# Fewer and larger placing transfers, and two PSUM banks that change places, in a fused adapter-and-attention kernel

## The chip, the cores and the metric

The kernel runs on one core of a Trainium2 chip. The metric is the device time of one execution in microseconds (us), from the first to the last instruction and what lies around it. The cores' engines are named as the profile names them: PE (TensorE, with PEld for its weight loads), DVE (VectorE), ACT (ScalarE), POOL (GpSimd) and SP (SyncE). Each runs its own instruction list in order, and they wait for one another on semaphores; SPq, ACTq and POOLq are the places in those lists where an engine issues a transfer.

## The reference

Three small layers with adapters are applied to a batch of 8 inputs `x` of 128 x 512, each added to the running sum, and then an attention layer:

```
x1 = x + (x W^T + b + 2 (x A[id]) B[id])
x2 = x1 + x1 W1[id]^T
x3 = x2 + (x2 B2[id]) A2[id]
q, k, v = x3 Wq^T, x3 Wk^T, x3 Wv^T        (32 query heads, 8 key heads, 128 wide)
q, k = rope(rmsnorm(q)), rope(rmsnorm(k))  (positions from the cache length)
k_all, v_all = 512 rows of the paged cache, then the 128 new rows
out = x3 + softmax(mask(q k_all^T * SCALE)) v_all Wo^T
```

Everything is in 32-bit floating point. The exact residual form of the small layers doesn't matter here; the change is in the attention.

## The kernel before, in words

The attention is cut into 64 units: one key head with its four query heads, for one of the 8 inputs. A unit has a score block of 128 queries x 640 keys per head. All engines run a loop over units, hand-scheduled as a software pipeline; in step n each engine works on unit n, on unit n + 1 (its projections and keys) and on units n - 1 and n - 2 (their values and output). PE's order in step n is written out in its own `step`:

```
score_pair(n, 0); project_queries(n + 1); score_pair(n, 1)
project_new_key(n + 1); turn_cached(n + 1); put_out(n - 2)
turn_rotated(n + 1); values(n - 1)
```

`score_pair` makes scores for two heads (lines 770 to 772, three products of high and low parts). `project_*` is line 870. `turn_cached` (line 891) transposes the 512 cached key rows into a PSUM bank; ACT then copies the high part out (`cached_high`, line 650) and DVE the low part (`cached_low`, line 1072, kt_lo). `values` (line 931) multiplies the transposed probabilities by the values, for heads 0 and 1 (pair 0) into bank ps_o0 and for heads 2 and 3 (pair 1) into bank ps_o1. `put_out` (lines 770 to 772 on ps_o) is the output projection, whose sum DVE adds to y (`add_out`, line 1162).

DVE's order in step n, after its head (`out_low(n - 2, 1)`), is: two `lowest` (line 1151), the weight cast, two `inverse`, the rotation of unit n + 1, two `lowest`, `turn_blocks(n, 0)` (line 1169), the variance and key rotation, `turn_blocks(n, 1)`, two `inverse`, `add_out(n - 2)`, `turn_blocks(n, 2)`, `turn_blocks(n, 3)`, `cached_low(n + 1)`, `rotated_low(n + 1)`, `gains(n + 1)`, `out_low(n - 1, 0)`, `set_mask(n + 1)`. ACT's order is: `out_high(n - 2, 1)`, `place_rest(n - 1)` (transfers), `exps`, `normalize`, squares, `exps`, `scale_key`, `normalize`, `cached_high(n + 1)`, `rotated_high(n + 1)`, `out_high(n - 1, 0)`.

Before `values`, the probabilities must be transposed. DVE transposes them in blocks of 32 x 32 (`turn_blocks`), and the blocks are put in their places through DRAM: SP writes the tile `blocks` to the DRAM tensor `blocks_placed` in two transfers of one head pair each (`send_blocks`, line 267; the first when two heads are turned, the second when four are), waits for both (line 378), and then four transfers bring it back into `prob_t`, 32 partitions each (`place_rows`, line 272), two issued by SP and two by ACT at the head of its next step. POOL gathers the cached rows with indirect transfers (line 505), k_raw for the keys and v_raw for the values; the values' tile is single, so its next gather waits until both pairs of `values` are done. SP also loads x_s and w_raw once per step.

In PSUM, bank ps_x holds only the transposed cached keys. Bank ps_o1 holds pair 1 of `values`, and then `put_out`'s sum; pair 1 therefore waits for `add_out` of the step (semaphore y_added).

Of the kernel before, what the change touches and what calls it, by code (L numbers as in the profile page):

```python
# [7 lines left out]
ALU = mybir.AluOpType  # L8
# [5 lines left out]
P = 128  # L14
# [34 lines left out]
def build(nc, x, x_t, ids0, ids1, ids2, table, lens, w0_t, bias0, lora_a, lora_b, w1_t, w2_b, w2_a,  # L49
          w_qkvo, q_norm, k_norm, k_rows, v_rows, inv_freq, row_in_table, ident_in, out):  # L50
    ctx = ExitStack()
    with ctx:
# [27 lines left out]
        v_row = sb("v_row", [P, 1], I32)  # L80
        blocks_dram = nc.dram_tensor("blocks_placed", [2 * NB, BLOCK, NB, CH * 2 * BLOCK], F32).ap()
        xt_dram = nc.dram_tensor("xt_split", [B, P, 2, HID], F32).ap()
# [113 lines left out]
        with ExitStack() as p2:  # L196
# [18 lines left out]
            prob = sb("prob", [P, GROUP, KEYS], scope=p2)  # L215
            blocks = sb("blocks", [P, 2, NB, CH, 2, BLOCK], scope=p2)
            prob_t = sb("prob_t", [P, NB * CH * GROUP * BLOCK], scope=p2)
# [43 lines left out]
            def turned_probs(c, pair):  # L261

                return prob_t[:, :].rearrange("p (t a c h q) -> p t h a c q", t=2, a=NB, c=CH, h=2)[:, pair, :, :, c, :]

            def send_blocks(issuer, pair):
# [4 lines left out]
            def place_rows(issuer, j):  # L270
# [11 lines left out]
            with nc.Block() as block:  # L282
                @block.sync
                def _(sp):
# [81 lines left out]
                    def place_blocks(n, first=False):  # L366

                        sp.wait_ge(blocks_turned, GROUP * n + 2)
                        sp.nop(nofuse=True)
                        if not first:  # L370
                            sp.wait_ge(pt_in, 16 * NB * n)
                            sp.nop(nofuse=True)
                        send_blocks(sp, 0)
                        sp.wait_ge(blocks_turned, GROUP * (n + 1))
                        sp.nop(nofuse=True)
# [188 lines left out]
                def _(act):  # L564
# [107 lines left out]

                    def cached_high(u, first=False):
# [3 lines left out]
                        copy(keys_of(kt_hi, u, 0, CACHE), ps_x[:, :]).then_inc(kc_hi_out, 1)  # L677

# [24 lines left out]

                    def place_rest(n, first=False):
                        act.wait_ge(blocks_out, 32 * (n + 1))
                        if not first:
                            act.wait_ge(pv_done, 2 * n)
                        for j in range(NB // 2, NB):
                            place_rows(act, j)

                    def step(n, last, head=True, out=True, first=False):
                        if head:
                            out_high(n - 2, 1, first=first)
                        if out:
                            place_rest(n - 1, first=not head)
# [12 lines left out]
                        normalize(n, 2)  # L728
                        normalize(n, 3)
                        if not last:  # L730
                            cached_high(n + 1, first=not out)
                            rotated_high(n + 1)
                        if out:
                            out_high(n - 1, 0, first=not head)
# [7 lines left out]
                    second_low_rank(B - 1)  # L742
                    cached_high(0, first=True)
                    scale_key(0)
# [9 lines left out]
                    out_high(UNITS - 2, 1)  # L754
                    place_rest(UNITS - 1)
                    out_high(UNITS - 1, 0)
# [3 lines left out]
                def _(pe):  # L760
# [125 lines left out]

                    def turn_cached(u):

                        pe.wait_ge(k_in, 16 * (u + 1))
                        for c in range(CCH):  # L890
                            mm = nc.tensor.transpose(ps_x[:, c * P:(c + 1) * P], k_raw[:, c * D:(c + 1) * D], ident[:, :])
                        mm.then_inc(kc_turned, 1)
# [25 lines left out]

                    def values(u, first=False):

                        pe.wait_ge(v_in, 16 * (u + 1))
                        pe.wait_ge(vn_moved, u + 1)
                        pe.wait_ge(pt_in, 16 * NB * (u + 1))
# [10 lines left out]

                    def put_out(u):

                        pe.wait_ge(ot_lo_out, 2 * u + 2)
                        for h in range(GROUP):
                            ot = ot_hi[:, h * P:(h + 1) * P], ot_lo[:, h * P:(h + 1) * P]
                            mm = three(ps_o1[:, :], ot, weight_rows(u, KT * WQKV + h * HID, HID), h == 0, h == GROUP - 1)  # L940
                        mm.then_inc(out_proj, 1)

                    def step(n, last, out=True, pv=True):
                        pe.wait_ge(qt_lo_out, n + 1)
# [5 lines left out]
                        if not last:  # L950
                            project_new_key(n + 1)
                            turn_cached(n + 1)
                        if out:
                            put_out(n - 2)
# [10 lines left out]
                    turn(ps_t2, x2[:, slot(B - 1), :], t2_done)  # L965
                    turn_cached(0)
                    layer_2_in(B // 2 - 1, 1)
# [6 lines left out]
                    step(1, False, out=False)  # L974
                    with pe.Fori(2, UNITS - 1) as n:
# [3 lines left out]
                    values(UNITS - 1)  # L979
                    put_out(UNITS - 1)  # L980

                @block.vector
                def _(dve):
# [148 lines left out]

                    def cached_low(u):
                        dve.wait_ge(kc_hi_out, u + 1)
                        rest(keys_of(kt_lo, u, 0, CACHE), ps_x[:, :], keys_of(kt_hi, u, 0, CACHE)).then_inc(kc_lo_out, 1)

# [22 lines left out]
                    def add_out(u):  # L1159
                        dve.wait_ge(out_proj, u + 1)  # L1160
                        yb = y[:, bass.ds(u & 7, 1), :].rearrange("p a c -> p (a c)")
                        nc.vector.tensor_tensor(yb, ps_o1[:, :], yb, ALU.add).then_inc(y_added, 1)  # L1162

                    def turn_blocks(n, h, first=False):

                        dve.wait_ge(prob_done, GROUP * n + h + 1)
                        if h == 0 and not first:
                            dve.wait_ge(blocks_out, 32 * n)
                        nc.vector.transpose(blocks[:, h // 2, :, :, h % 2, :].rearrange("p j c q -> p c j q"),  # L1169
                                            prob[:, h, :].rearrange("p (c j k) -> p c j k", c=CH, j=NB)).then_inc(blocks_turned, 1)  # L1170

                    def step(n, weights, last, head=True, out=True, first=False):
# [28 lines left out]
                        if not last:  # L1201
                            cached_low(n + 1)
                            rotated_low(n + 1)
# [17 lines left out]
                    gains(0)  # L1221
                    cached_low(0)
                    rotated_low(0)
# [85 lines left out]
```

## Time and profile before

| | |
|---|---|
| time, three runs | 1164.61, 1165.8, 1166.7 us; median 1165.8 us |
| the profiled execution | 1164.61 us; its span 1162.9 us |
| busy share of the span | PE 97%, PEld 84%, DVE 73%, ACT 59%, POOL 41% |
| moved by DMA | 277.30 MB, mean 238 GB/s |

The profile page divides the span into 40 equal slices. The first four hold the small layers, the others the 64 units at 15.86 us each. The timeline gives for each instruction its start and its duration; an "x8" behind it says that eight like ones were merged into one row, and "[0.91 <-PE ps_o L772]" that the engine sat idle 0.91 us before it and what ended that. "PEclk" is the granted clock of TensorE, 1.00 for the higher of its two levels (2.4 GHz) and 0.50 for the lower (1.2 GHz). The ends of matmuls are modelled, so the pace of PE is best read from the starts of successive ones.

### The profile page before, as it was taken

The page shows a single profiled execution, that of the slowest core. Times are in us where ns is not written, and L with a number is a line of the kernel's source. Part 1 is how long each engine was busy: PE and PEld are TensorE (multiplying, and loading weights), DVE is VectorE, ACT ScalarE, POOL GpSimd, SP SyncE. Part 2 cuts the span into 40 slices and gives each one's busy share as a digit, 9 for nine tenths or more (in the row PEclk, how much of TensorE's full clock was granted, in tenths as well). Part 3 has the DMA queues.
Part 4 walks back from the last instruction along what each step waited for, and adds up shares of the span by engine and source line. Part 5 has one row for each costly group of instructions (what it writes and reads, how often), then busy time and mean ns, then how long its engine had stood idle before and what let it go on. Part 6 is the DMA issues. An engine that isn't in the chain of part 4 may idle for free. (4 is left out here: it accounts for less than half of the span.)

```text
span 1162.9 us, 27332 instructions
## 1 busy us (share of the span) xinstructions
PE 1124.7 (97%) x6112; PEld 974.8 (84%) x6112; DVE 844.8 (73%) x2167; ACT 683.1 (59%) x1914; POOL 475.6 (41%) x570
## 2 busy tenths in 40 slices
PE   5999799999999999999999999999999999999996
PEld 3555688898988898988898988898988898988884
DVE  2334677877887877887877887877887877777772
ACT  2223466666666666666666666666666666666661
POOL 6852244443444443444443444443444443333320
PEclk9999799999999999999999999999999999999999
DMA  6673488787887787787787787787787788777774
GB/s 181 190 270 140 151 244 250 236 258 251 256 265 247 239 262 247 253 264 248 238 261 247 255 264 246 238 259 254 251 266 243 238 256 258 229 245 234 239 223 142
DMA packets 125672, 277.30 MB, mean 238 GB/s; under 512 B 13656, under 2 KB 79320, under 8 KB 124634
## 3 DMA queue, kind: packets, MB, share of 16 engines
q1 hardware_dynamic: 78536, 194.28, 47.7%
q10 hardware_dynamic: 35970, 46.15, 16.1%
q0 software_dynamic: 11152, 36.72, 11.4%
q14 instruction: 9, 0.07, 0.0%
q8 instruction: 5, 0.08, 0.0%
HBM read 186.92 MB, written 90.18 MB: 238 GB/s over the span
## 5 line engine op out<-in xcount | busy, mean ns | idle before, releaser
L697 ACT ACTIVATE prob<-prob,low 128x640 f32<-128x640 f32 x256 | 210.1, 826 | 133.0 <-DVE low L1151 133.0
L931 PE MATMUL ps_o<-prob_t,v_raw 128*128 128x256 f32 x1024 | 243.6, 381 | 6.5 <-DMA v_raw<-v_rows_dram,v_row 6.5
L1151 DVE CUSTOM_DVE_ANT_0 prob<-ps_s,mask,q_gain 128x640 f32<-128x640 f32 x256 | 215.6, 879 | 36.7 <-PE ps_s L772 36.7
L931 PEld LDWEIGHTS ps_o<-prob_t,v_raw 128*128 128x128 f32 x1024 | 190.4, 191 | 30.8 <-DMA v_raw<-v_rows_dram,v_row 7.3
L1169 DVE STREAM_TRANSPOSE blocks<-prob 128x640 f32<-128x640 f32 x256 | 207.1, 828 | 2.0 <-ACT prob L702 2.0
L702 ACT ACTIVATE prob<-prob,inv 128x640 f32<-128x640 f32 x256 | 196.7, 816 | 0.6 <-DVE inv L1157 0.6
L770 PE MATMUL ps_s<-kt_hi,qt_hi 128*128 (+1 forms) x512 | 172.1, 336 | 5.3 <-DVE kt_lo L1072 3.8
L870 PE MATMUL ps_q<-w_hi,x_s 128*128 (+1 forms) x512 | 173.0, 398 | 0.0
L772 PE MATMUL ps_s<-kt_hi,qt_lo 128*128 (+1 forms) x512 | 160.5, 314 | 0.0
L771 PE MATMUL ps_s<-kt_lo,qt_hi 128*128 (+1 forms) x512 | 160.3, 313 | 0.0
L650 ACT ACTIVATE ot_hi<-ps_o 128x256 fp32r<-128x256 f32 x128 | 49.1, 384 | 175.7 <-PE ps_o L931 175.7
L106 POOL TENSOR_TENSOR w_lo<-w_raw,w_hi 128x640 f32 (+1 forms) x64 | 100.6, 1572 | 99.2 <-DVE w_hi L100 97.9
L532 POOL COPY v_new<-v_next 128x128 f32 (+1 forms) x64 | 18.3, 286 | 277.9 <-PE ps_o L931 271.8
L521 POOL TENSOR_TENSOR rot<-rot_a,rot_b 128x512 f32<-128x512 f32 x64 | 83.3, 1301 | 91.1 <-DVE rot_b L1098 91.1
L870 PEld LDWEIGHTS ps_q<-w_hi,x_s 128*128 128x128 f32 x512 | 97.2, 190 | 21.1
L770 PE MATMUL ps_o<-w_hi,ot_hi 128*128 (+1 forms) x256 | 106.4, 415 | 1.9 <-DVE ot_lo L1072 1.9
L770 PEld LDWEIGHTS ps_s<-kt_hi,qt_hi 128*128 128x128 f32 x512 | 97.3, 190 | 10.8 <-DVE kt_lo L1072 4.4
L525 POOL TENSOR_TENSOR rstd<-var,neg_half 128x5 f32<-128x5 f32 x64 | 77.0, 1203 | 69.8 <-DVE var L1106 69.8
L870 PE MATMUL ps_q<-w_lo,x_s 128*128 (+1 forms) x256 | 101.8, 398 | 0.0
L771 PEld LDWEIGHTS ps_s<-kt_lo,qt_hi 128*128 128x128 f32 x512 | 97.4, 190 | 4.6
L870 PE MATMUL ps_kv<-w_hi,x_s 128*128 (+1 forms) x512 | 100.9, 281 | 0.0
L772 PE MATMUL ps_o<-w_hi,ot_lo 128*128 (+1 forms) x256 | 100.9, 394 | 0.0
(134 smaller groups left out, 2156.6 us busy)
## 6 DMA issues: line engine op xcount, KB each, us to landing
blocks_placed<-blocks SPq DMA_DIRECT2D x128, 640.0 KB, 3.6
prob_t<-blocks_placed ACTq DMA_DIRECT2D x128, 320.0 KB, 5.2
prob_t<-blocks_placed SPq DMA_DIRECT2D x128, 320.0 KB, 6.4
x_s<-xt_split SPq DMA_DIRECT2D x64, 512.0 KB, 3.7
w_raw<-w_qkvo_dram SPq DMA_DIRECT2D x55, 320.0 KB, 3.8
w<-w_t_dram SPq DMA_DIRECT2D x8, 1024.0 KB, 5.2
xt_split<-x3t ACTq DMA_DIRECT2D x8, 512.0 KB, 3.9
w_raw<-w_qkvo_dram POOLq DMA_DIRECT2D x9, 320.0 KB, 4.1
```

What stands on the lines that cost most here:

```text
L106: return nc.gpsimd.tensor_tensor(lo, raw, hi.bitcast(F32), ALU.subtract)
L521: nc.gpsimd.tensor_tensor(rot[:, 0:GROUP, :], rot_a[:, 0:GROUP, :], rot_b[:, 0:GROUP, :], ALU.add).then_inc(q_summed, 1)
L525: nc.gpsimd.tensor_tensor(rstd[:, :], var[:, :], neg_half[:, :], ALU.pow).then_inc(rstd_done, 1)
L697: nc.scalar.activation(prob[:, h, :], prob[:, h, :], ACT.Exp, bias=low[:, h:h + 1], scale=-1.0, accum_out=total[:, h:h + 1]).then_inc(exp_ ...
L702: nc.scalar.activation(prob[:, h, :], prob[:, h, :], ACT.Copy, scale=inv[:, h:h + 1]).then_inc(prob_done, 1)
L770: nc.tensor.matmul(dst, lh, rh, start=first, stop=False)
L771: nc.tensor.matmul(dst, lh, rl, start=False, stop=False)
L772: return nc.tensor.matmul(dst, ll, rh, start=False, stop=final)
L870: mm = nc.tensor.matmul(dst, x_s[:, int(i % 3 == 2), k * P:(k + 1) * P], w_rest if i % 3 == 1 else w, start=i == 0, stop=i == 3 * KT - 1)
L931: mm = nc.tensor.matmul(ps_o[pair][:, 0:PAIR], v, turned_probs(c, pair), start=c == 0, stop=c == CH - 1)
L1151: nc.vector.tensor_tensor_reduce(out=prob[:, h, :], in0=ps_s[:, score_slot(h):score_slot(h) + KEYS], in1=mask[:, :], scale=q_gain[:, h:h + ...
L1169: nc.vector.transpose(blocks[:, h // 2, :, :, h % 2, :].rearrange("p j c q -> p c j q"), prob[:, h, :].rearrange("p (c j k) -> p c j k", c ...
```

## The change

Transfers. `blocks` and `blocks_placed` get a layout in which all four heads lie side by side. The blocks are now sent in four transfers of 32 partitions each (`send_blocks(issuer, a)`), all of them once four heads are turned: two issued by SP and two by ACT (`send_half`, between `rotated_high` and `out_high(n - 1, 0)`). They come back in one transfer of all 128 partitions, issued by SP alone. ACT's `place_rest` at the head of its step is gone.

PSUM. `put_out` now sums in ps_x, and waits for `add_out` of the unit before. `turn_cached` of units 1 to 63 now writes ps_o1 (it waits for the second `out_low` of unit n - 2), and `cached_high` and `cached_low` read from it. Pair 1 of `values` still writes ps_o1; in place of y_added it waits for kc_lo_out, that is, for `cached_low(n + 1)` of the same step. No engine's other work changes its order.

```
-                issuer.dma_start(blocks_dram[pair * NB:(pair + 1) * NB, :, :, :].rearrange("a i j r -> (a i) (j r)"),
-                                 blocks[:, pair, :, :, :, :].rearrange("p j c h q -> p (j c h q)")).then_inc(blocks_out, 16)
-                issuer.dma_start(prob_t[j * BLOCK:(j + 1) * BLOCK, :].rearrange("p (a r) -> p a r", a=2 * NB),
-                                 blocks_dram[:, :, j, :].rearrange("a i r -> i a r")).then_inc(pt_in, 16)
+                issuer.dma_start(blocks_dram[:, :, a, :].rearrange("j i r -> i j r"),
+                                 blocks[a * BLOCK:(a + 1) * BLOCK, :, :, :, :].rearrange("p j c h q -> p j (c h q)")).then_inc(blocks_out, 16)
...
                     def place_blocks(n, first=False):
-                        sp.wait_ge(blocks_turned, GROUP * n + 2)
-                        send_blocks(sp, 0)
                         sp.wait_ge(blocks_turned, GROUP * (n + 1))
-                        send_blocks(sp, 1)
-                        sp.wait_ge(blocks_out, 32 * (n + 1))
+                        if not first:
+                            sp.wait_ge(pt_in, 16 * n)
+                        for a in range(NB // 2):
+                            send_blocks(sp, a)
+                        sp.wait_ge(blocks_out, 16 * NB * (n + 1))
                         if not first:
                             sp.wait_ge(pv_done, 2 * n)
-                        for j in range(NB // 2):
-                            place_rows(sp, j)
+                        sp.dma_start(prob_t[:, :], blocks_dram.rearrange("j i a r -> (j i) (a r)")).then_inc(pt_in, 16)
...
+                    def send_half(n, first=False):
+                        act.wait_ge(blocks_turned, GROUP * (n + 1))
+                        if not first:
+                            act.wait_ge(pt_in, 16 * n)
+                        for a in range(NB // 2, NB):
+                            send_blocks(act, a)
...
-                    def turn_cached(u):
+                    def turn_cached(u, bank, evicted=None):
+                        if evicted is not None:
+                            pe.wait_ge(ot_lo_out, evicted)
                         pe.wait_ge(k_in, 16 * (u + 1))
...
-                    def values(u, first=False):
+                    def values(u, cached, first=False):
                         for pair in (0, 1):
-                            if pair == 1 and not first:
-                                pe.wait_ge(y_added, u)
+                            if pair == 1:
+                                pe.wait_ge(kc_lo_out, cached)
...
-                    def put_out(u):
+                    def put_out(u, first=False):
+                        if not first:
+                            pe.wait_ge(y_added, u)
                         pe.wait_ge(ot_lo_out, 2 * u + 2)
-                            mm = three(ps_o1[:, :], ot, ...)
+                            mm = three(ps_x[:, :], ot, ...)
...
-                            values(n - 1, first=not out)
+                            values(n - 1, n + 1 if last else n + 2, first=not out)
```

## Rows read from the trace of the kernel before

**Rows 1.** The page: busy us of each engine, its share of the span, instructions.

```profile
PE 1124.7 (97%) x6112; PEld 974.8 (84%) x6112; DVE 844.8 (73%) x2167; ACT 683.1 (59%) x1914; POOL 475.6 (41%) x570
```

**Rows 2.** Stretches: length, busy us of PE, PEld, DVE, ACT, POOL, granted clock, DMA.

```profile
1126.00:1137.00 11.00, 7.50 (x41) 6.24 (x40) 7.93 (x19) 6.84 (x13) 1.45 (x3) 1.00 0.77 215
...
176.00:1121.00 945.00, 945.00 (x5306) 847.20 (x5305) 747.04 (x1962) 609.73 (x1734) 385.79 (x468) 1.00 0.79 250
...
140.40:143.20 2.80, 2.80 (x11) 2.80 (x12) 0.40 (x2) 0.00 (x0) 0.00 (x0) 0.50 0.55 226
586.75:589.55 2.80, 2.80 (x18) 2.64 (x17) 1.52 (x5) 0.38 (x1) 1.38 (x3) 1.00 0.27 108
```

**Rows 3.** Timeline of PE, DVE and ACT around `values` in one middle step.

```profile
582.47 0.69 DVE L1162 TENSOR_TENSOR y<-ps_o,y 128x512 f32 x1 [0.91 <-PE ps_o L772]
...
582.51 1.60 PEld L931 LDWEIGHTS ps_o<-prob_t,v_raw 128*128 128x128 f32 x8
...
583.07 1.56 DVE L1169 STREAM_TRANSPOSE blocks<-prob 128x640 f32<-128x640 f32 x2
...
584.56 0.65 DVE L1072 TENSOR_TENSOR kt_lo<-ps_x,kt_hi 128x512 f32 x1
584.57 1.70 PEld L931 LDWEIGHTS ps_o<-prob_t,v_raw 128*128 128x128 f32 x8
...
584.78 1.89 PE L931 MATMUL ps_o<-prob_t,v_raw 128*128 128x256 f32 x8
584.98 0.38 ACT L650 ACTIVATE ot_hi<-ps_o 128x256 fp32r<-128x256 f32 x1 [0.77 <-PE ps_o L931]
```

**Rows 4.** DVE's kt_lo operations, 172 to 1125 us (duration in ns), then step 1's timeline.

```profile
L1072 DVE TENSOR_TENSOR kt_lo<-ps_x,kt_hi x61: 650/652/655, 172.2 to 1123.8; 128x512 f32 x61
...
155.98 0.65 DVE L1072 TENSOR_TENSOR kt_lo<-ps_x,kt_hi 128x512 fp32r<-128x512 f32 x1
...
156.62 0.59 PE L931 MATMUL ps_o<-prob_t,v_raw 128*128 128x256 f32 x2
```

**Rows 5.** Timeline of the last `put_out`: PE starts again after waiting for DVE.

```profile
1156.13 0.42 DVE L1072 TENSOR_TENSOR ot_lo<-ps_o,ot_hi 128x256 fp32r<-128x256 f32 x1 [1.73 <-ACT ot_hi L650]
...
1156.95 0.39 PE L771 MATMUL ps_o<-w_lo,ot_hi 128*128 128x512 f32 x1
...
1157.18 0.40 PE L772 MATMUL ps_o<-w_hi,ot_lo 128*128 128x512 f32 x1
```

**Rows 6.** Transfers of the whole run: count, size, median us from issue to landing.

```profile
blocks_placed<-blocks SPq DMA_DIRECT2D x128, 640.0 KB, 3.6
...
prob_t<-blocks_placed SPq DMA_DIRECT2D x128, 320.0 KB, 6.4
...
v_raw<-v_rows_dram,v_row POOLq DMA_INDIRECT x64, 7.5
```

**Rows 7.** Rates: 598 to 600 us; ACT's queue, whole run; POOL's, 588.8 to 596.

```profile
DMA packets 255, 0.84 MB, mean 421 GB/s; under 512 B 26, under 2 KB 26, under 8 KB 255
...
q10 hardware_dynamic: 35970, 46.15, 16.1%
...
q0 software_dynamic: 80, 0.26, 11.2%
```

**Rows 8.** Timeline of transfer issues, from the middle step into the next.

```profile
584.72 0.33 SPq L267 DMA_DIRECT2D blocks_placed<-blocks  x1
...
588.59 0.97 POOL L505 DMA_INDIRECT v_raw<-v_rows_dram,v_row  x1 [0.77 <-POOL v_row L502]
588.66 0.85 ACTq L272 DMA_DIRECT2D prob_t<-blocks_placed  x2
```

**Rows 9.** Timeline of the last step: PE waits for the gathered values twice.

```profile
1136.41 1.99 PE L931 MATMUL ps_o<-prob_t,v_raw 128*128 128x256 f32 x8 [2.01 <-DMA v_raw<-v_rows_dram,v_row]
...
1137.04 0.32 SPq L267 DMA_DIRECT2D blocks_placed<-blocks  x1
...
1149.41 3.35 PE L931 MATMUL ps_o<-prob_t,v_raw 128*128 128x256 f32 x8 [4.46 <-DMA v_raw<-v_rows_dram,v_row]
```

More of the change, by code:

```diff
@@ L80, in build @@
         v_row = sb("v_row", [P, 1], I32)
-        blocks_dram = nc.dram_tensor("blocks_placed", [2 * NB, BLOCK, NB, CH * 2 * BLOCK], F32).ap()
+        blocks_dram = nc.dram_tensor("blocks_placed", [NB, BLOCK, NB, CH * GROUP * BLOCK], F32).ap()
         xt_dram = nc.dram_tensor("xt_split", [B, P, 2, HID], F32).ap()
@@ L215, in build @@
             prob = sb("prob", [P, GROUP, KEYS], scope=p2)
-            blocks = sb("blocks", [P, 2, NB, CH, 2, BLOCK], scope=p2)
+            blocks = sb("blocks", [P, NB, CH, GROUP, BLOCK], scope=p2)
             prob_t = sb("prob_t", [P, NB * CH * GROUP * BLOCK], scope=p2)
@@ L261, in turned_probs, with send_blocks @@
             def turned_probs(c, pair):
-                return prob_t[:, :].rearrange("p (t a c h q) -> p t h a c q", t=2, a=NB, c=CH, h=2)[:, pair, :, :, c, :]
-            def send_blocks(issuer, pair):
-                issuer.dma_start(blocks_dram[pair * NB:(pair + 1) * NB, :, :, :].rearrange("a i j r -> (a i) (j r)"),
-                                 blocks[:, pair, :, :, :, :].rearrange("p j c h q -> p (j c h q)")).then_inc(blocks_out, 16)
-            def place_rows(issuer, j):
-                issuer.dma_start(prob_t[j * BLOCK:(j + 1) * BLOCK, :].rearrange("p (a r) -> p a r", a=2 * NB),
-                                 blocks_dram[:, :, j, :].rearrange("a i r -> i a r")).then_inc(pt_in, 16)
+                return prob_t[:, :].rearrange("p (a c h q) -> p h a c q", a=NB, c=CH, h=GROUP)[:, 2 * pair:2 * pair + 2, :, c, :]
+            def send_blocks(issuer, a):
+                issuer.dma_start(blocks_dram[:, :, a, :].rearrange("j i r -> i j r"),
+                                 blocks[a * BLOCK:(a + 1) * BLOCK, :, :, :, :].rearrange("p j c h q -> p j (c h q)")).then_inc(blocks_out, 16)
             def next_value(u):
@@ L671, in scale_key, with cached_high @@
                         nc.scalar.activation(rot[:, GROUP, :], key_sum[:, :], ACT.Copy, scale=rstd[:, GROUP:GROUP + 1]).then_inc(key_scaled, 1)
-                    def cached_high(u, first=False):
+                    def cached_high(u, bank, first=False):
                         act.wait_ge(kc_turned, u + 1)
@@ L676, in cached_high @@
                             act.wait_ge(scores, GROUP * (u - 1))
-                        copy(keys_of(kt_hi, u, 0, CACHE), ps_x[:, :]).then_inc(kc_hi_out, 1)
+                        copy(keys_of(kt_hi, u, 0, CACHE), bank[:, :]).then_inc(kc_hi_out, 1)
                     def rotated_high(u):
@@ L702, in normalize @@
                         nc.scalar.activation(prob[:, h, :], prob[:, h, :], ACT.Copy, scale=inv[:, h:h + 1]).then_inc(prob_done, 1)
-                    def place_rest(n, first=False):
-                        act.wait_ge(blocks_out, 32 * (n + 1))
+                    def send_half(n, first=False):
+                        act.wait_ge(blocks_turned, GROUP * (n + 1))
                         if not first:
-                            act.wait_ge(pv_done, 2 * n)
-                        for j in range(NB // 2, NB):
-                            place_rows(act, j)
+                            act.wait_ge(pt_in, 16 * n)
+                        for a in range(NB // 2, NB):
+                            send_blocks(act, a)
                     def step(n, last, head=True, out=True, first=False):
@@ L713, in step @@
                             out_high(n - 2, 1, first=first)
-                        if out:
-                            place_rest(n - 1, first=not head)
                         exps(n, 0)
@@ L730, in step @@
                         if not last:
-                            cached_high(n + 1, first=not out)
+                            cached_high(n + 1, ps_o1, first=not out)
                             rotated_high(n + 1)
+                        send_half(n, first=not out)
                         if out:
@@ L742, in _ @@
                     second_low_rank(B - 1)
-                    cached_high(0, first=True)
+                    cached_high(0, ps_x, first=True)
                     scale_key(0)
@@ L754, in _ @@
                     out_high(UNITS - 2, 1)
-                    place_rest(UNITS - 1)
                     out_high(UNITS - 1, 0)
@@ L939, in put_out, with step @@
                             ot = ot_hi[:, h * P:(h + 1) * P], ot_lo[:, h * P:(h + 1) * P]
-                            mm = three(ps_o1[:, :], ot, weight_rows(u, KT * WQKV + h * HID, HID), h == 0, h == GROUP - 1)
+                            mm = three(ps_x[:, :], ot, weight_rows(u, KT * WQKV + h * HID, HID), h == 0, h == GROUP - 1)
                         mm.then_inc(out_proj, 1)
-                    def step(n, last, out=True, pv=True):
+                    def step(n, last, out=True, pv=True, first=False):
                         pe.wait_ge(qt_lo_out, n + 1)
@@ L951, in step @@
                             project_new_key(n + 1)
-                            turn_cached(n + 1)
+                            turn_cached(n + 1, ps_o1, 2 * (n - 1) if out else None)
                         if out:
-                            put_out(n - 2)
+                            put_out(n - 2, first=first)
                         if not last:
@@ L965, in _ @@
                     turn(ps_t2, x2[:, slot(B - 1), :], t2_done)
-                    turn_cached(0)
+                    turn_cached(0, ps_x)
                     layer_2_in(B // 2 - 1, 1)
@@ L974, in _ @@
                     step(1, False, out=False)
-                    with pe.Fori(2, UNITS - 1) as n:
+                    step(2, False, first=True)
+                    with pe.Fori(3, UNITS - 1) as n:
                         step(n, False)
@@ L978, in _ @@
                     put_out(UNITS - 2)
-                    values(UNITS - 1)
+                    values(UNITS - 1, UNITS)
                     put_out(UNITS - 1)
@@ L1131, in weights_high, with cached_low @@
                         weight_high(nc.vector.tensor_copy, n + AHEAD, w_raw[:, 0, :]).then_inc(w_rounded, 1)
-                    def cached_low(u):
+                    def cached_low(u, bank):
                         dve.wait_ge(kc_hi_out, u + 1)
-                        rest(keys_of(kt_lo, u, 0, CACHE), ps_x[:, :], keys_of(kt_hi, u, 0, CACHE)).then_inc(kc_lo_out, 1)
+                        rest(keys_of(kt_lo, u, 0, CACHE), bank[:, :], keys_of(kt_hi, u, 0, CACHE)).then_inc(kc_lo_out, 1)
                     def rotated_low(u):
@@ L1161, in add_out @@
                         yb = y[:, bass.ds(u & 7, 1), :].rearrange("p a c -> p (a c)")
-                        nc.vector.tensor_tensor(yb, ps_o1[:, :], yb, ALU.add).then_inc(y_added, 1)
+                        nc.vector.tensor_tensor(yb, ps_x[:, :], yb, ALU.add).then_inc(y_added, 1)
                     def turn_blocks(n, h, first=False):
@@ L1167, in turn_blocks @@
                         if h == 0 and not first:
-                            dve.wait_ge(blocks_out, 32 * n)
-                        nc.vector.transpose(blocks[:, h // 2, :, :, h % 2, :].rearrange("p j c q -> p c j q"),
+                            dve.wait_ge(blocks_out, 16 * NB * n)
+                        nc.vector.transpose(blocks[:, :, :, h, :].rearrange("p j c q -> p c j q"),
                                             prob[:, h, :].rearrange("p (c j k) -> p c j k", c=CH, j=NB)).then_inc(blocks_turned, 1)
@@ L1201, in step @@
                         if not last:
-                            cached_low(n + 1)
+                            cached_low(n + 1, ps_o1)
                             rotated_low(n + 1)
@@ L1221, in _ @@
                     gains(0)
-                    cached_low(0)
+                    cached_low(0, ps_x)
                     rotated_low(0)
```

8 lines of the change are left out of this document (3 added, 5 removed).

## The prediction

> **What bounds the kernel now.** I read the page first, for the busy shares [rows 1], then the stretches, for how much of that is one long uniform phase [rows 2]. PE is busy 97% of the span. From 176 to 1121 us it is busy 945.00 of 945.00 us at granted clock 1.00: not one wait of PE shows in sixty steps, while DVE has 198 us free in that stretch (945.00 - 747.04) and ACT more. So the middle of the kernel lasts as long as PE's list of matmuls. Shortening other work there gains nothing, and each wait put into PE's list is paid in full, once per step. The third view is the timeline of one middle step [rows 3], read for what would stand at each place where the change adds a wait; the fourth, one operation over all steps [rows 4], shows that the steps are alike: 61 `cached_low` from 172.2 to 1123.8, so (1123.8 - 172.2) / 60 = 15.86 us a step. Last come the transfers and the end of the kernel [rows 5 to 9].
>
> **The change, part by part. 1, the wait of pair 1 for `cached_low`.** This is the dear one. In rows 3 pair 1's matmuls start at 584.78 (weights from 584.57), right behind pair 0's, with no gap. `cached_low`, which now has to be done first, runs from 584.56 to 584.56 + 0.65 = 585.21. DVE can't be there sooner: it waited 0.91 us for `put_out`'s last matmul, then has `add_out` from 582.47, two `turn_blocks` from 583.07, and `cached_low` right behind them. ACT's half, `cached_high`, isn't what is waited for: DVE's row shows no idle time before it. So PE would have to stop after pair 0.
>
> How long? The release comes at 585.21. The cost of starting again is in rows 5: `ot_lo` ended at 1156.13 + 0.42 = 1156.55, and the second matmul after it started at 1156.95, the third 0.23 later; the first therefore stands as if begun at 1156.95 - 0.23 = 1156.72, which is 0.17 after the release. Pair 1 then starts as if at 585.21 + 0.17 = 585.38 in place of 584.78: 0.60 us lost. Does it come back? DVE's chain starts from a PE event (the end of `put_out`) and DVE idled 0.91 us before it, so when PE is later DVE is as much later, and the next step has the same gap; the scores that follow pair 1 are simply delayed. Nothing else on PE waits there, so nothing absorbs it. Queued behind it on PE are all scores of the next step, for which DVE's `lowest` waits, and ACT after that.
>
> How often? The wait takes effect in steps 1 to 62; in step 63 the count it asks for is long reached. Steps 2 to 62 are the 61 operations of rows 4, all of one length (650 to 655 ns) and one step apart, and PE never idles among them [rows 2], so each stands to pair 1 as the middle one does. Step 1 has no `add_out`: there `cached_low` ends at 155.98 + 0.65 = 156.63, 0.01 after pair 1's start at 156.62, which makes 0.18 us. Sum: 61 x 0.60 + 0.18 = 36.8 us. Bounds: if PE restarts for nothing, 0.43 a step, 26 us; if chain and restart are 0.2 longer, 0.80 a step, 49 us. I take 0.60, the measured restart.
>
> **2, the other new waits.** `put_out` waits for `add_out` of the unit before, done a step earlier (by 582.47 + 0.69 = 583.16 in rows 3). `turn_cached` waits for the second `out_low`, which stands at the head of DVE's step, before the first `lowest`; by `turn_cached` PE has had to see both of those `lowest` done. Both waits find their count reached, and PE's four waits in front of pair 0, reached too, leave no idle time [rows 2]: zero, or 0.05 us each at worst (6 us in all, within the bound above). The removed wait on y_added was over at 583.16, before 584.57, and gains nothing.
>
> **3, the transfers.** Now [rows 3, 6, 8]: the second 640 KB leaves at 584.72, and the way back is issued from 588.66, landing 6.4 us later on SP's queue, about 595. After: four sends of 320 KB leave from 584.7, two issues on each of SP and ACT (about 0.4 us each). They move 640 KB more after the last turn than before; at the 421 GB/s that one queue alone reached [rows 7] that is 1.6 us, so landing takes about 3.6 + 1.6 = 5.2, plus the second issue, at 590.3. The single 1280 KB return is 1.31 MB, 3.1 us at that rate; the fixed part of a landing is 3.6 - 0.66 MB / 421 GB/s = 2.0 us; with the gathered values beside it (0.26 MB, 0.6 us) it lands in 5.7, at 596.1. PE wants it for pair 0 of the next step, 582.51 + 15.86 + 0.60 = 598.97. It is hidden by 2.9 us. The worst I can draw: sends 7.2 (two times 3.6), return at the rate of ACT's queue, which carries nearly only the small returning pieces: 46.15 MB in 16.1% of 1162.9 us, 246 GB/s [rows 7], so 1.31 MB in 5.3, plus 2.0. That is 584.7 + 0.4 + 7.2 + 7.3 = 599.6, or 0.6 late. The gather of v_raw is issued at 588.59 and takes 7.5, so 596.1 against 582.51 + 15.86 = 598.37; both shift by 0.60, and it keeps 2.3 us unless the larger pieces crowd it out. Saved: ACT's 0.85 us of issues at 588.66 ahead of its exps, for which PE doesn't wait. Added: 0.85 us of issues before `out_high(n - 1, 0)`, which slips from 584.98 to about 584.7 + 0.85 = 585.6. Behind it only DVE's `out_low(n - 1, 0)` waits, at the end of DVE's step, for a `put_out` that comes a step later; uncovered, 0.6 us. All zero in the middle.
>
> The Trainium skill ("DMA: Bandwidth & Descriptors", section Bandwidth) asks for transfers of 1 MiB or more, and its fit for a single transfer (section Anatomy of one DMA: 2.0 us + bytes / 436e3) gives an estimate of 5.0 us for the whole return, against the 6.4 us that rows 6 show for a quarter beside three others. By that rule the change makes the return quicker; taken alone it would shorten a wait that PE does not have, and the sum by it is the same.
>
> **4, the end.** In the last step PE waits 2.01 and then 4.46 us for the gathered values [rows 9]. `prob_t` came back well before. After, the sends leave at about 1137.0 (in the times of before), land by 1142.6, and the return by 1148.3, against v_raw's 1149.4: close. I put 0.7 us on it; bounds -0.5 and +2.
>
> Sum against the profiled execution's own time: 1164.6 + 36.8 + 0.7 = 1202.1. The median of the runs is 1.2 us above that execution, so I forecast 1203 us.
>
> **The rivals.** *Transfers late (8%).* If both bad bounds in 3 hold, pair 0 waits as well, 0.6 us a step more: 1203 + 61 x 0.6 = 1240. For it: DMA share is 0.79 in the middle, the sends no longer start early, and a large return may delay the 2 KB rows of v_raw. Against: 2.9 us of slack at the rates seen.
>
> *The clock falls (3%).* After the stop that ended at 140.40 us PE ran at 0.50: 11 matmuls in 2.80 us against 18 later [rows 2], 1.1 us lost. If every stop did that, 61 x 1.1 = 67 more, about 1270. Against: after the 2.01 us stop at 1136.41 the clock stayed at 1.00 [rows 2, 9], and the new stop is 0.6.
>
> *The stop is absorbed (5%), no change at 1166.* PEld is busy 847.20 of 945.00, so if PE had slack behind its matmuls, 0.6 us would vanish in it. Against: the matmuls' starts are evenly paced, 0.23 us apart in rows 5, and PE has no backlog to draw on. This is what a rule of the Trainium skill, "Perfetto Trace Analysis", Identifying the Most-Contended Engine, would suggest: headroom on TensorE is judged by weight-load busy share, not matmul busy share, here 90% and not 100%.
>
> *Faster (2%).* One mechanism can do it: DVE's chain from `put_out` to `cached_low` gets shorter. It takes 585.21 - 582.47 = 2.74 us; if the new layout of `blocks` made each `turn_blocks` 0.3 us shorter (0.6 in all, from 0.78), pair 1 would not wait, and a return that relieves v_raw could take up to 4 us off the end: about 1162. The row that bears on it is 1.56 us for two [rows 3]: the same elements in the same order, with another distance between output pieces, for which no row shows a faster form.
>
> *The stop as forecast (82%)*: 1191 to 1217.
>
> **How the numbers follow.** The time is that of the likeliest case. Its range comes from part 1: 1165.8 + 26 - 0.5 = 1191 and 1165.8 + 49 + 2 = 1217. It holds 82% by itself, so it is the range. A measurement of this kernel can tell about 0.2% from no change. Slower by more than that: 82 + 8 + 3 = 93%; within it 5%; faster 2%.
>
> **What would show it.** In the profile after: a new row among PE's waits, line of `values`, waiting for DVE kt_lo, 62 times, about 36 us in all, 0.5 to 0.6 each; a step of 16.46 us; PE busy near 94%; DVE's `add_out` still waiting about 0.9 for PE; the granted clock still 1.00; no wait of pair 0 for prob_t in the middle. Wrong if kt_lo's end falls before pair 0's, if PE waits for `prob_t` or v_raw each step, or if the stop is there and the step is still 15.86.

## The result and the profile after

| | median us | runs | ratio to before, 95% interval |
|---|---|---|---|
| before | 1165.7 | 4 (1164.61 to 1166.7) | |
| after | 1200.57 | 4 (1197.84 to 1202.65) | 1.0298 (1.0275 to 1.0321) |

The changed kernel is 3.0% slower, 34.9 us by the medians, against 1203 forecast. Its profiled execution took 1196.06 us with a span of 1194.4, which is 1.8 us below the fastest of the four runs in the table; its start was early, as the sum below shows. First the page's busy shares, for [rows 1], and its totals of waits for PE and PEld (who waited for whom: us in total, times, longest):

```profile
PE 1140.0 (95%) x6112; PEld 967.9 (81%) x6112; DVE 852.1 (71%) x2167; ACT 683.5 (57%) x1914; POOL 475.5 (40%) x570
...
PEld ps_o L923 <- DVE kt_lo L1067: 43.5, 62, 0.7
...
PE ps_o L923 <- DVE kt_lo L1067: 18.7, 59, 0.3
```

PE did the same 6112 matmuls, and a wait that didn't exist stands behind `values` (now line 923): pair 1 for `cached_low` (kt_lo, now line 1067), 62 times by the weight loads. The long stretch, for the third of [rows 2], then the 61 `cached_low` of steps 2 to 62, for [rows 4]:

```profile
176.00:1121.00 945.00, 926.85 (x5120) 812.00 (x5119) 726.68 (x1894) 588.89 (x1674) 374.77 (x454) 1.00 0.76 242
...
L1067 DVE TENSOR_TENSOR kt_lo<-ps_o,kt_hi x61: 650/651/652, 167.0 to 1153.0; 128x512 f32 x61
```

A step takes (1153.0 - 167.0) / 60 = 16.43 us, 0.57 more than the 15.86 of before. The granted clock is still 1.00. The timeline of a middle step shows where, for [rows 3] (this view ends at 596 us, so its last rows for PE and PEld count only the first 5 and 6 of pair 1's matmuls and loads):

```profile
592.16 0.69 DVE L1157 TENSOR_TENSOR y<-ps_x,y 128x512 f32 x1 [0.91 <-PE ps_x L762]
...
592.20 1.60 PEld L923 LDWEIGHTS ps_o<-prob_t,v_raw 128*128 128x128 f32 x8
...
592.76 1.56 DVE L1164 STREAM_TRANSPOSE blocks<-prob 128x640 f32<-128x640 f32 x2
...
594.04 0.59 PE L923 MATMUL ps_o<-prob_t,v_new 128*128 128x256 f32 x2
594.25 0.65 DVE L1067 TENSOR_TENSOR kt_lo<-ps_o,kt_hi 128x512 f32 x1
594.43 0.80 ACTq L267 DMA_DIRECT2D blocks_placed<-blocks  x2
594.52 0.81 SPq L267 DMA_DIRECT2D blocks_placed<-blocks  x2
...
594.95 1.16 PEld L923 LDWEIGHTS ps_o<-prob_t,v_raw 128*128 128x128 f32 x6 [0.72 <-DVE kt_lo L1067]
594.95 1.35 PE L923 MATMUL ps_o<-prob_t,v_raw 128*128 128x256 f32 x5 [0.32 <-DVE kt_lo L1067]
595.41 0.39 ACT L642 ACTIVATE ot_hi<-ps_o 128x256 fp32r<-128x256 f32 x1 [1.51 <-PE ps_o L923]
```

DVE's chain has kept its distances: `add_out` still waits 0.91 us for PE, and `cached_low` still starts 2.09 us after it (594.25 - 592.16, as 584.56 - 582.47). It ends at 594.90, and PE goes on at 594.95. Note that neither idle figure is the cost. The matmul row says 0.32, because the modelled end of pair 0's last matmul reaches into the gap; the weight load's row says 0.72, because in the stream of before a load started ahead of its matmul (584.57 against 584.78), and now both start at 594.95. The cost is the difference of the steps, 0.57 us.

Transfers, for [rows 6], with the issues of the same step and of its return:

```profile
prob_t<-blocks_placed SPq DMA_DIRECT2D x64, 1280.0 KB, 5.8
blocks_placed<-blocks ACTq DMA_DIRECT2D x128, 320.0 KB, 3.9
blocks_placed<-blocks SPq DMA_DIRECT2D x128, 320.0 KB, 4.8
```

```profile
600.94 0.34 SPq L375 DMA_DIRECT2D prob_t<-blocks_placed  x1
```

The whole return lands in 5.8 us; of before, a quarter beside three others took 6.4 us on SP's queue and 5.2 on ACT's. It is issued 6.4 us after the sends and lands at about 606.7; PE needs it at 592.20 + 16.43 = 608.63, so 1.9 us are left. That is by the median; the slowest return of the run took 8.5 us, and PE waited for one, issued at 1126.31:

```profile
1135.00 1.32 PE L923 MATMUL ps_o<-prob_t,v_raw 128*128 128x256 f32 x5 [0.22 <-DMA prob_t<-blocks_placed]
```

Pair 0 is late for want of prob_t there, once in the 61 steps. It cost nothing: pair 1's stop in that step is shorter by as much, and from pair 1 of the step before (1120.82) to pair 1 of this one (1137.26) it is 16.44 us, a usual step. The end of the kernel, for [rows 9]:

```profile
1166.09 1.97 PE L923 MATMUL ps_o<-prob_t,v_raw 128*128 128x256 f32 x8 [1.90 <-DMA prob_t<-blocks_placed]
...
1173.27 0.34 SPq L375 DMA_DIRECT2D prob_t<-blocks_placed  x1
...
1180.52 3.75 PE L923 MATMUL ps_o<-prob_t,v_raw 128*128 128x256 f32 x8 [5.84 <-DMA prob_t<-blocks_placed]
```

PE now waits there for prob_t and no longer for v_raw, and 1.4 us longer (5.84 against 4.46). The two profiled spans add up so: step 1's `cached_low` to step 62's, 1002.4 against 967.8 us, 34.6 more; from there to the end 1194.4 - 1153.0 = 41.4 against 1162.9 - 1123.8 = 39.1, 2.3 more, of which 0.57 is step 62's stop; and ahead of step 1, 150.6 against 155.98, 5.4 less. 34.6 + 2.3 - 5.4 = 31.5. That start differs from execution to execution, in kernels that hardly differ up to there: step 1's `cached_low` started at 151.8, 157.5, 152.3 and 156.1 us in the first four experiments.

### The profile page after: what moved, and what is told of

The parts are those of the page before. It is cut to its first block, busy times and chain, and to the rows that moved or that the text cites. A ratio compares the mean times of both kernels' runs of the same rounds, so it can differ in the third digit from the quotient of the medians.

```text
span 1194.4 us, 27223 instructions
## 1 busy us (share of the span) xinstructions
PE 1140.0 (95%) x6112; PEld 967.9 (81%) x6112; DVE 852.1 (71%) x2167; ACT 683.5 (57%) x1914; POOL 475.5 (40%) x570
## 3 DMA queue, kind: packets, MB, share of 16 engines
q10 hardware_dynamic: 19586, 46.15, 13.5%
## 4 chain that ended last, share of the span: by engine, by line
PE 80%; DVE 13%; issue 3%; DMA 2%; DVEq 1%; ACT 1%; POOL 0%; SPq 0%; ACTq 0%; POOLq 0%
PE ps_q L860 15%; PE ps_o L923 14%; PE ps_kv L860 7%; PE ps_s L760 6%; PE ps_s L762 6%; PE ps_s L761 6%; DVE blocks L1164 5%; PE ps_x L762 5%; PE ps_x L760 5%; PE ps_x L761 5%; DVE y L1157 4%; DVE kt_lo L1067 3%; PE ps_l L792 2%; PE ps_o L883 2%; PE ps_t L754 1%
## 5 line engine op out<-in xcount | busy, mean ns | idle before, releaser
L923 PE MATMUL ps_o<-prob_t,v_raw 128*128 128x256 f32 x1024 | 250.6, 388 | 26.7 <-DVE kt_lo L1067 18.7
L923 PEld LDWEIGHTS ps_o<-prob_t,v_raw 128*128 128x128 f32 x1024 | 185.6, 191 | 73.0 <-DVE kt_lo L1067 43.5
L760 PE MATMUL ps_s<-kt_hi,qt_hi 128*128 (+2 forms) x512 | 172.0, 336 | 5.3 <-DVE kt_lo L1067 3.8
L762 PE MATMUL ps_s<-kt_hi,qt_lo 128*128 (+2 forms) x512 | 160.2, 313 | 0.0
L761 PE MATMUL ps_s<-kt_lo,qt_hi 128*128 (+2 forms) x512 | 160.0, 312 | 0.0
L1067 DVE TENSOR_TENSOR ot_lo<-ps_o,ot_hi 128x256 fp32r<-128x256 f32 x128 | 54.3, 424 | 93.3 <-ACT ot_hi L642 89.1
L760 PE MATMUL ps_x<-w_hi,ot_hi 128*128 (+1 forms) x256 | 106.3, 415 | 2.0 <-DVE ot_lo L1067 2.0
L517 POOL TENSOR_TENSOR rstd<-var,neg_half 128x5 f32<-128x5 f32 x64 | 77.0, 1203 | 69.9 <-DVE var L1101 69.9
```

Of the source, the lines that this page charges most:

```text
L760: nc.tensor.matmul(dst, lh, rh, start=first, stop=False)
L761: nc.tensor.matmul(dst, lh, rl, start=False, stop=False)
L762: return nc.tensor.matmul(dst, ll, rh, start=False, stop=final)
L923: mm = nc.tensor.matmul(ps_o[pair][:, 0:PAIR], v, turned_probs(c, pair), start=c == 0, stop=c == CH - 1)
L1067: return nc.vector.tensor_tensor(dst, src, high.bitcast(F32), ALU.subtract)
```

## The experiments

Two theories stood after the result. The wait theory: the whole loss is pair 1's wait for `cached_low`. The rivals: the later, larger transfers cost part of it; or the use of the other bank and the waits that came with it do. Ratios are to runs of the kernel before on the same chip.

| experiment | median us | before | ratio, 95% interval | step us |
|---|---|---|---|---|
| e1 transfers only | 1165.79 | 1164.82 | 1.0012 (0.9995 to 1.0029) | 15.86 |
| e2 banks only | 1199.57 | 1164.82 | 1.0287 (1.0267 to 1.0307) | 16.43 |
| e3 `cached_low` one earlier | 1165.87 | 1164.82 | 1.0006 (0.9993 to 1.0020) | 15.86 |
| e4 `add_out` behind it | 1165.39 | 1164.82 | 1.0002 (0.9984 to 1.0019) | 15.87 |
| e5 after, 4 transposes behind the wait | 1227.5 | 1165.67 | 1.0536 (1.0496 to 1.0576) | 16.88 |
| e6 before, 4 transposes | 1191.41 | 1165.67 | 1.0220 (1.0179 to 1.0260) | 16.29 |
| e8 after, 8 behind the wait | 1255.83 | 1165.67 | 1.0779 (1.0738 to 1.0819) | 17.32 |
| e9 after, 4 ahead of the wait | 1202.25 | 1163.49 | 1.0320 (1.0294 to 1.0346) | 16.43 |
| e10 after, 8 ahead of the wait | 1219.25 | 1163.49 | 1.0481 (1.0455 to 1.0506) | 16.71 |
| e7 before, last gathers moved | 1164.28 | 1165.67 | 0.9978 (0.9958 to 0.9998) | 15.87 |
| e11 banks, `add_out` late, gathers | 1162.52 | 1163.49 | 0.9995 (0.9980 to 1.0011) | 15.86 |

Steps are read from the first and the last `cached_low`, as above.

**e1, the new transfers with the old banks.** The new banks and all their waits are undone:

```diff
...
-                            if pair == 1:
-                                pe.wait_ge(kc_lo_out, cached)
+                            if pair == 1 and not first:
+                                pe.wait_ge(y_added, u)
...
```

> The new transfers with the PSUM banks and their waits as before. Wait theory (the step is 0.58 us longer because pair 1 of values waits for cached_low): the step returns to 15.86 us and no wait of PE stands in the middle; only the end may differ, since the return is issued 1.0 us later against the last put_out and prob_t, not v_raw, was last there: 1166 to 1168 us. Transfer rival (the later, larger transfers cost part of the 35 us): over 1172 us.

Measured 1.0012. In the long stretch PE is full again:

```profile
176.00:1121.00 945.00, 945.00 (x5306) 847.26 (x5305) 752.23 (x1962) 609.26 (x1734) 383.44 (x467) 1.00 0.78 249
```

So the transfers cost nothing per step. The median is 1.0 us above before; the interval reaches from 0.6 us less to 3.4 us more, so this run can't say whether the end costs anything.

**e2, the new banks with the old transfers**, the other half:

```diff
...
-                issuer.dma_start(blocks_dram[:, :, a, :].rearrange("j i r -> i j r"), ...)
+                issuer.dma_start(blocks_dram[pair * NB:(pair + 1) * NB, :, :, :].rearrange("a i j r -> (a i) (j r)"), ...)
...
```

> The new PSUM banks and waits with the transfers as before. Wait theory: a step of 16.43 us, and 1165.7 + 61 x 0.576 = 1200.8 us, less up to 1 us because the end keeps the old transfers: 1199 to 1202 us. Transfer rival: under 1190 us.

Measured 1199.57 us, 34.8 above before, with the wait in the profile and a step of (1159.9 - 173.9) / 60 = 16.43 us:

```profile
PE ps_o L933 <- DVE kt_lo L1077: 19.3, 61, 0.3
...
L1077 DVE TENSOR_TENSOR kt_lo<-ps_o,kt_hi x61: 650/651/652, 173.9 to 1159.9; 128x512 f32 x61
```

The transfer rival falls: the banks half alone loses all of it.

**e3, the changed kernel with `cached_low` one operation earlier on DVE.** All banks and waits stay.

```diff
                         turn_blocks(n, 2)
+                        if not last:
+                            cached_low(n + 1, ps_o1)
                         turn_blocks(n, 3)
                         if not last:
-                            cached_low(n + 1, ps_o1)
                             rotated_low(n + 1)
```

> The changed kernel with DVE's cached_low moved ahead of the last turn_blocks, by one operation of 0.78 us. Wait theory: cached_low then ends about 0.78 us earlier, 0.2 us before pair 1 wants to start, so the stop disappears: a step of 15.86 us, 1166 to 1169 us. Rival (put_out's or turn_cached's new waits, or the bank's use itself, cost the time): stays near 1200 us. Half way, 1175 to 1190 us, would say that both do. The sends leave 0.65 us later than in the changed kernel; if the transfers have no slack a wait of pair 0 for prob_t shows up.

```profile
610.80 0.69 DVE L1157 TENSOR_TENSOR y<-ps_x,y 128x512 f32 x1 [0.91 <-PE ps_x L762]
...
611.41 0.83 DVE L1164 STREAM_TRANSPOSE blocks<-prob 128x640 f32<-128x640 f32 x1
...
612.17 0.65 DVE L1067 TENSOR_TENSOR kt_lo<-ps_o,kt_hi 128x512 f32 x1
...
612.74 0.83 DVE L1164 STREAM_TRANSPOSE blocks<-prob 128x640 f32<-128x640 f32 x1
612.90 1.70 PEld L923 LDWEIGHTS ps_o<-prob_t,v_raw 128*128 128x128 f32 x8
```

`cached_low` ends at 612.82, and pair 1's weights go in at 612.90 with no idle time: the same bank and the same semaphore wait, reached 0.08 us ahead, cost nothing. The bank rival falls. The sends leave later here. The return is issued 6.5 us before PE's pair 0 at 610.85, with a median landing of 5.5 us: 1.0 us is left, and no wait of PE for prob_t appears between 160 and 1120 us.

```profile
604.30 0.34 SPq L375 DMA_DIRECT2D prob_t<-blocks_placed  x1
```

**e4, the changed kernel with `add_out` moved behind `cached_low`**, which takes DVE's wait for PE out of the chain:

```diff
                         inverse(n, 3)
-                        if head:
-                            add_out(n - 2)
                         turn_blocks(n, 2)
...
                             gains(n + 1)
+                        if head:
+                            add_out(n - 2)
                         if out:
                             out_low(n - 1, 0)
```

> The changed kernel with DVE's add_out moved behind cached_low and rotated_low, so that DVE's chain to cached_low no longer starts from the end of put_out on PE but from ACT's normalize. Wait theory: cached_low comes 0.7 us earlier or more, no stop, a step of 15.86 us, 1166 to 1168 us. Rival (the stop comes from ACT's part of the eviction or from the bank itself): the stop stays, near 1200 us.

Measured 1.0002, and PE is busy 944.98 of 945.00 us in the stretch. As the forecast put it, DVE couldn't be there sooner because it had waited 0.91 us for `put_out`. Now it waits for ACT's normalize instead, and that wait is nearly as long:

```profile
598.59 1.57 DVE L1164 STREAM_TRANSPOSE blocks<-prob 128x640 f32<-128x640 f32 x2 [0.84 <-ACT prob L694]
...
600.09 0.65 DVE L1067 TENSOR_TENSOR kt_lo<-ps_o,kt_hi 128x512 f32 x1
...
600.79 1.67 PEld L923 LDWEIGHTS ps_o<-prob_t,v_raw 128*128 128x128 f32 x8
```

`cached_low` ends at 600.74, only 0.05 us before pair 1's weights. The stop is gone, but the margin is as thin as in e3.

**e5, e6 and e8: work put at the place.** Transposes of the unit matrix go into an unused corner of ps_s. The added wait for low_done asks that DVE has read the scores that lie in ps_s beside it; e6 and e9 show no idle time of PE before it in the middle. In e6 the lines stand behind the wait for y_added. The code of e5:

```diff
                             if pair == 1:
                                 pe.wait_ge(kc_lo_out, cached)
+                            if pair == 1 and filler:
+                                pe.wait_ge(low_done, GROUP * (u + 2))
+                                for c in range(4):
+                                    nc.tensor.transpose(ps_s[:, 0:P], ident[:, :], ident[:, :])
                             for c in range(CH):
...
```

> The changed kernel with four more 128x128 transposes on PE between pair 0 and pair 1, into an unused corner of ps_s, ahead of the wait for cached_low (in 63 steps). Four of them take 0.43 us in before's trace. Theory (PE stands still there until DVE is done): they fall into the stop and cost nothing or nearly so, 0 to 2 us: 1200 to 1203 us, and the idle time shown shrinks. Rival (PE is not really idle there, or restarts cost by themselves): 0.43 x 62 = 27 us more, 1227 us.

> The kernel before with the same four transposes at the same place. PE has no idle time there, so each is paid: 62 x 0.43 = 27 us, 1191 to 1193 us. If PE had slack behind its matmuls (the rival that judges by the weight loads' busy share), part of it would vanish: under 1180 us.

> The changed kernel with eight transposes there, 0.86 us, more than the stop of 0.58 us. Theory: only what sticks out is paid: the step is 15.86 + 0.86 = 16.72 us, 0.29 x 61 = 18 us more than the changed kernel: 1216 to 1220 us. Rival: 62 x 0.86 = 53 us more, 1254 us.

The expectations of e5 and e8 describe another kernel than the one that ran. As the diff shows, the transposes stood behind the wait for `cached_low`, and so they are no test of whether the stop is free for other work. The profile of e5 says it by which instruction waits:

```profile
608.60 0.65 PE L924 MATMUL ps_s<-ident 128*128 128x128 f32 x4 [0.40 <-DVE kt_lo L1071]
```

Read as what they are, they agree with the theory: behind the wait everything is paid, 0.45 us a step for four (16.88 - 16.43) and 0.89 for eight (17.32 - 16.43). e6 stands as meant: in the kernel before, four transposes cost 16.29 - 15.86 = 0.43 us a step and 25.7 us in all, with PEld busy 846.61 us of 945. PE has no slack behind its matmuls.

**e9 and e10: the transposes ahead of the wait.** The same lines, above `if pair == 1:`.

```diff
+                            if pair == 1 and filler:
+                                pe.wait_ge(low_done, GROUP * (u + 2))
+                                for c in range(4):
+                                    nc.tensor.transpose(ps_s[:, 0:P], ident[:, :], ident[:, :])
                             if pair == 1:
                                 pe.wait_ge(kc_lo_out, cached)
```

> The four transposes again, now truly between pair 0 and the wait for cached_low; in the two kernels before this one they stood behind that wait. Theory: 0.43 us of work falls into a stop of 0.58 us and costs 0 to 2 us: 1200 to 1203 us, with a step of 16.43 us. Rival (the stop is paid beside any work, for instance as a restart cost): 1227 us, as with the transposes behind the wait.

> Eight transposes, 0.86 us, ahead of the wait. Theory: the stop of 0.58 us is filled and 0.28 us stick out: a step of 16.72 us, 17 us above the changed kernel, 1216 to 1220 us, and no wait for cached_low is left. Rival: 1256 us, as with eight behind the wait.

The timeline of e9, then that of e10, at the place:

```profile
601.01 0.65 DVE L1071 TENSOR_TENSOR kt_lo<-ps_o,kt_hi 128x512 f32 x1
...
601.24 0.60 PE L922 MATMUL ps_s<-ident 128*128 128x128 f32 x4
...
601.72 1.99 PE L927 MATMUL ps_o<-prob_t,v_raw 128*128 128x256 f32 x8
```

```profile
606.78 0.65 DVE L1071 TENSOR_TENSOR kt_lo<-ps_o,kt_hi 128x512 f32 x1
...
607.00 1.04 PE L922 MATMUL ps_s<-ident 128*128 128x128 f32 x8
...
607.77 1.60 PEld L927 LDWEIGHTS ps_o<-prob_t,v_raw 128*128 128x128 f32 x8
```

Four transposes are free: the step stays at (1159.5 - 173.9) / 60 = 16.43 us, where the same four behind the wait cost 0.45. Eight make it (1175.0 - 172.2) / 60 = 16.71, 17.2 us more over the same 60 steps or 0.29 each: the stop is filled and the rest sticks out. `cached_low` ends there at 607.43, before pair 1's weights at 607.77, and no wait for it is left in the profile. With 0.86 us as the price of eight, twice what four cost in e6, that gives the size of the stop from outside: 0.86 - 0.29 = 0.57 us. By the medians e9 is 3.2% above before and the changed kernel 3.0%, with intervals that overlap, so whole runs agree with the step but are too coarse to show it alone.

**e7 and e11: the end.** Both profiles show PE waiting at the end for transfers, so two versions touch only that. In e7 the kernel before gathers unit 62's values into the cached keys' tile and unit 63's a step earlier:

```diff
+                    pool.wait_ge(kc_turned, UNITS)
+                    gather(UNITS, k_row, k_row_set, k_raw, v_rows, k_in, unit=UNITS - 2)
+                    move_new_value(UNITS - 2, True)
+                    pool.wait_ge(pv_done, 2 * (UNITS - 2))
+                    gather(UNITS - 2, v_row, v_row_set, v_raw, v_rows, v_in, unit=UNITS - 1)
...
-                    next_values(UNITS - 1)
```

> The kernel before with only the last two gathers of values changed: unit 62's go into the tile of the cached keys, which is free by then, and unit 63's into the values' tile a step earlier. The two waits of PE for v_raw in the last step (2.01 and 4.46 us) go; what stands last then is prob_t's return, expected 2 to 3 us before v_raw was. Gain 3 to 6 us: 1159.5 to 1162.5 us, ratio 0.995 to 0.997. If the return of prob_t is as late as v_raw was, only the first 2 us come, ratio 0.998.

```profile
1137.48 1.97 PE L937 MATMUL ps_o<-prob_t,k_raw 128*128 128x256 f32 x8 [1.59 <-DMA prob_t<-blocks_placed]
...
1149.84 2.60 PE L937 MATMUL ps_o<-prob_t,v_raw 128*128 128x256 f32 x8 [3.86 <-DMA prob_t<-blocks_placed]
```

Less than the gain expected: 0.9978, against 0.995 to 0.997; it is the second case that was named, 0.998 if prob_t is as late as v_raw was. Both waits for v_raw are gone, but prob_t stands right behind each, 1.59 in place of 2.01 us and 3.86 in place of 4.46. e11 puts e4's order on the old transfers and adds the same end:

> The transfers of before, the new banks with DVE's add_out behind cached_low (no stop), and the last two gathers of values rearranged as in e7. The middle stays at 15.86 us a step, which is PE's own work, so nothing is to be won there; the end gives what e7 gave (ratio 0.998), at best 1 us more because the last turned blocks come 0.4 us earlier: 1162 to 1165 us, ratio 0.996 to 0.999.

Measured 0.9995 with an interval across 1 (0.9980 to 1.0011), where 0.996 to 0.999 was expected; its step is 15.86 us. No version that beats the kernel before clearly was found; e7's 0.2% is the most, at the edge of what can be told.

## Why the prediction was right, point by point, and where it missed

**What bounds the kernel.** Right: PE's list. e6 shows it directly, e1, e3 and e4 by coming back to it. The rival of absorption, 5%, falls with the step of 16.43 us and with e6: with the weight loads busy 90% of the stretch, 0.43 us of added matmuls cost 0.43. The weight-load share is one of the two measures by which the Trainium skill ("Perfetto Trace Analysis", Identifying the Most-Contended Engine) judges TensorE's headroom. It left 10% here; the measurement decides, and none of it could be used.

**Part 1, the wait.** Right in place, cause and count: 62 waits, in front of pair 1, for DVE's `cached_low`, with DVE's 0.91 us wait for PE kept. The stop was 0.57 us, not 0.60: the release came as forecast (0.43 after pair 1 could have started), which leaves 0.57 - 0.43 = 0.14 for the restart in place of the 0.17 taken from rows 5. Over 61 steps that makes the forecast 1.8 us too high. The end, below, made it too low, so that the two misses cancel in part: the 2.4 us between the forecast 1203 and the measured 1200.6 are no measure of either.

**Part 2, the other new waits.** Right, zero: e3 and e4 keep them all and run steps of 15.86 and 15.87 us.

**Part 3, the transfers.** Hidden, as forecast (e1). The size of the cover was off: 1.9 us and not 2.9, because the sends held SP for 6.4 us and not 5.6. e3 used up half of the rest without a wait. Medians hid the spread: one late return did reach PE, in the step shown above, and only the stop behind it kept it from costing time. The rival of late transfers, 8%, falls with e1 and e2. The return took 5.8 us, where 5.7 was worked out from rows and 5.0 was the estimate by the Trainium skill's fit ("DMA: Bandwidth & Descriptors", Anatomy of one DMA), which was made on single transfers that POOL issues.

**Part 4, the end.** Sized too low in the profiled execution: 1.7 us beside the stop, against 0.7 (bounds -0.5 and +2). The return waited for the late sends, and was issued 1173.27 - 1166.09 = 7.2 us after the first of the last step's two `values` began, where before it was 4.7 (1141.08 against 1136.41). It then landed 7.2 us later (5.7 was worked out), so prob_t came last. Of the 1.7, 1.4 are the longer second wait, while the first is 0.1 shorter. Another 0.4 came behind them (1180.52 to the end at 1194.4 is 13.9 us, 1149.41 to 1162.9 was 13.5): the granted clock fell behind the wait of 5.84 us, and was 0.51 for 4.2 us, against 0.59 over as long in before, behind 4.46.

```profile
1180.50:1184.70 4.20, 4.18 (x10) 3.40 (x11) 0.00 (x0) 0.00 (x0) 0.00 (x0) 0.51 0.06 24
```

By the medians e1 puts the end at 1.0, with an interval that holds zero.

**The other rivals.** The clock (3%) did not fall in the middle: 1.00 from 176 to 1121 us, with a stop of 0.57 us in every step. The forecast's own evidence was thin, since the stretch of rows 2 ends 0.6 us behind the 2.01 us stop; the trace of before bears it out further on (1.00 from 1137.00 to 1149.40 us). Faster (2%) asked for shorter `turn_blocks`; two of them took 1.56 us before and after.

**What it said one would see.** Missed: "about 36 us in all, 0.5 to 0.6 each" and PE busy near 94%. The page shows 18.7 us at the matmuls, 43.5 at the weight loads and PE at 95%, since each is bent by how starts and ends are recorded. The step of 16.46 us was the good measure (16.43).

## What to carry to other kernels

When one engine is without a gap for hundreds of microseconds, list for every wait that a change puts into its queue when the count is reached and when the engine gets there; a difference of half a microsecond, once a step, is the whole result, and gains elsewhere are worth nothing, as e1 showed for the transfers. A wait moved onto the product of another engine inherits that engine's chain: look what that chain itself waits for, as here DVE's `add_out` waited for PE a moment before, and move that out of it (e4) or the needed operation forward (e3). Then read the new margin, which here was 0.05 and 0.08 us. Measure such a stop by the step, and if in doubt by putting work of known length ahead of the wait and behind it.

## What the runs showed that was not expected

The start of the kernel varies by some 7 us between executions. The changed kernel and e5, e8, e9 and e10 are the same up to step 1's `cached_low`, and it starts at 150.6, 152.1, 155.2, 157.2 and 155.1 us in their profiles. Before's profile is 5.4 us later there than after's. Of these, 3.4 us stand already at the first `turn_rotated` of PE, at 120.22 against 116.80 us. In the two steps that follow, PE's waits are the same 2.3 and 2.9 us in both, but the granted clock is lower in before: 0.80 from 124 to 137 us and 0.78 from 140.4 to 154, against 0.88 from 120 to 133 and 0.85 from 136 to 150 in after. What sets how long the lower level lasts there stays open, and so does what made the first 3.4 us.
